# Two small projections by quarters of the columns, and another order of work at the start and the end, in a two-layer cross-attention on one core

### What does this kernel compute?

```
# layer 0: 16 heads of 16 channels, per batch
q, k, v = Wq @ x + bq, Wk @ ctx + bk, Wv @ ctx + bv
attn = softmax(q_h^T k_h / sqrt(16))                 # 512 x 512 for each head
mean, ex2 = attn @ v, attn @ v^2                     # moments, per head
std  = sqrt(relu(ex2 - mean^2))
x1   = instance_norm(x) * std + mean                 # 256 x 512
# layer 1: one head, 32 channels of q2 and k2
q2, k2, v2 = W1q @ x1 + b1q, W1k @ ctx + b1k, W1v @ ctx + b1v    # 32, 32, 256 rows x 512
out  = v2 @ softmax(q2^T k2)^T + x1
```

### Which lines change?

q2 and k2 are no longer made 96 rows at a time. Each of the four quarters of the columns (128 of 512) is projected with the 32 untiled columns of weights into its own 32 rows of PSUM. ScalarE rounds the 128 x 128 result, VectorE makes the rest, and both copy the four 32 x 128 pieces into the 96 rows: four copies on ScalarE and eight on VectorE for each of q2 and k2. At the start the rows of the first half of the first stack are loaded ahead of the weights of the later stages. At the end, the last batch has a table of its own (`AT_LAST`), its fillers take slots of the ring in place of `spare`, the root of the small statistics has an event of its own, and the last result is stored by halves. `UNITS` and `AT` have new values.

```diff
-UNITS = (2, 1, 2, 1, 2, 1, 1, 2, 1, 0, 1, 1, 1, 2, 1, 3, 0, 3, 1, 2, 2, 2)
+UNITS = (2, 1, 1, 2, 2, 1, 1, 2, 1, 0, 1, 1, 1, 2, 1, 3, 0, 3, 1, 2, 2, 2)
...
+AT_LAST = {
+    ("k2", 0): 25, ("v2", 0): 34, ("v2", 1): 35, ("q2", 0): 42, ("s2", 0): 42, ("s2", 1): 43, ("s2", 2): 44,
+    ("s2", 3): 45, ("t2", 0): 48, ("t2", 1): 49, ("o2", 0): 50, ("o2", 1): 56, "mask": 24, "x sums 0": 27,
+    "x sums 1": 28, "mean^2": 33, "sqrt": 33, "scale 0": 47, "result": 56, "mask x 0": 19, "mask x 1": 20,
+    "invert": 26, "stats": 27, "mean": 28, "ex2": 29, "var": 36, "x scale": 36, "x shift": 36, "x mask": 39,
+    "scale 1": 49, "gather dens": 23, "gather mean": 28, "gather ex2": 24, "store inv": 28, "load inv": 29,
+    "sqrt x": 33,
+}
...
+def home(b, kind, d, n):
+    return slot(kind, d, n)[:, 0, :] if b >= BATCHES else spare
...
             sp.wait_ge(wq_in, 32)
...
+            sp.wait_ge(consts, CONSTS[0])
+            sp.wait_ge(ones_made, ONES[0])
+            load_first(1, 0)
+            sp.wait_ge(mask_scaled, 1)
+            sp.dma_start(maskrow_dram, mask_f).then_inc(maskrow_out, 16)
+            load_first(1, 1)
+            load_first(0, 0)
+            sp.wait_ge(maskrow_out, 16)
+            load_mask_rows(0, 0, 0)
+            load_first(0, 1)
             for dst, src in ((wv_sb, wvT), (w1v_sb, w1vT), (w1q_sb, w1qT), (w1k_sb, w1kT)):
                 sp.dma_start(dst[:, :, :], src.rearrange("(c p) o -> p c o", p=P)).then_inc(weights_in, 16)
...
+            def project_quarters(dst, w, data):
+                for c in range(CH):
+                    for g in range(KB):
+                        last = nc.tensor.matmul(dst[D1 * g:D1 * g + D1, 0:P], w[:, c, :], data[:, c, g * P:g * P + P],
+                                                start=(c == 0), stop=(c == CH - 1))
+                return last
...
                 elif kind == "q2":
                     pe.wait_ge(*x1_made.after(d, 2))
-                    last = project(spare[0:P1, :], w1q_sb, slice(0, P1), x1)
+                    last = project_quarters(dst, w1q_sb, x1)
                 elif kind == "s2":
-                    pe.wait_ge(*q2_made.after(d, 1))
-                    pe.wait_ge(*k2_made.after(d, 1))
+                    pe.wait_ge(*q2_rows.after(d, 3 * KB))
+                    pe.wait_ge(*k2_rows.after(d, 3 * KB))
...
-                            nc.scalar.activation(q2[:, :], spare[0:P1, :], ACT.Identity, bias=b1q_sb[:, :])\
+                            nc.scalar.activation(q2_parts[:, 0, :], ps[:, 0:P], ACT.Identity, bias=b1q_sb[:, :])\
                                 .then_inc(q2_hi.sem, 1)
+                            act.wait_ge(*made["s2"].after(d - 1, KB))
+                            act.wait_ge(*q2_hi.after(d, 1))
+                            for g in range(KB):
+                                nc.scalar.activation(q2[0:D1, g * P:g * P + P],
+                                                     q2_parts[D1 * g:D1 * g + D1, 0, :].bitcast(fp32), ACT.Copy)\
+                                    .then_inc(q2_rows.sem, 1)
...
+            for half in range(CH):
+                act.wait_ge(*result_made.after(BATCHES - 1, half + 1))
+                act.dma_start(out[BATCHES - 1, half * P:half * P + P, :], x1[:, half, :]).then_inc(result_out.sem, 16)
...
-            def split_q2(d):
+            def split_q2(d, ps):
                 dve.wait_ge(*q2_hi.after(d, 1))
-                nc.vector.scalar_tensor_tensor(out=q2[64:96, :], in0=spare[64:96, :], scalar=b1q_sb[64:96, :],
-                                               in1=q2[64:96, :].bitcast(fp32), op0=ALU.add, op1=ALU.subtract)\
+                nc.vector.scalar_tensor_tensor(out=q2_parts[:, 1, :], in0=ps[:, 0:P], scalar=b1q_sb[:, :],
+                                               in1=q2_parts[:, 0, :].bitcast(fp32), op0=ALU.add, op1=ALU.subtract)\
                     .then_inc(q2_made.sem, 1)
+                dve.wait_ge(*made["s2"].after(d - 1, KB))
+                for g in range(KB):
+                    nc.vector.tensor_copy(out=q2[1 * D1:1 * D1 + D1, g * P:g * P + P],
+                                          in_=q2_parts[D1 * g:D1 * g + D1, 0, :].bitcast(fp32)).then_inc(q2_rows.sem, 1)
+                dve.wait_ge(*q2_made.after(d, 1))
+                for g in range(KB):
+                    nc.vector.tensor_copy(out=q2[2 * D1:2 * D1 + D1, g * P:g * P + P],
+                                          in_=q2_parts[D1 * g:D1 * g + D1, 1, :].bitcast(fp32)).then_inc(q2_rows.sem, 1)
```

More of the change, by code:

```diff
@@ L49 @@
 assert all(sum(_by.values()) == 4 * len(Q_PARTS) for _by in STACK_LOADS.values())
-assert all(AT[_e] >= AT["gather dens"] for _e in ("gather mean", "gather ex2"))
-assert all(AT[f"{_e} 0"] <= AT[f"{_e} 1"] for _e in ("mask x", "x sums"))
+assert all(_t[_e] >= _t["gather dens"] for _t in (AT, AT_LAST) for _e in ("gather mean", "gather ex2"))
+assert all(_t[f"{_e} 0"] <= _t[f"{_e} 1"] for _t in (AT, AT_LAST) for _e in ("mask x", "x sums"))
+assert all(_t[_e] < _t[_e[0], _e[1] + 1] for _t in (AT, AT_LAST) for _e in _t
+           if isinstance(_e, tuple) and (_e[0], _e[1] + 1) in _t)
@@ L77, with exists, when, due @@
 assert len(PAIR_END) == HALF
-FIRST, LAST = -2, B + 1
+BATCHES = B
+FIRST, LAST = -2, BATCHES + 1
+def exists(d):
+    return 0 <= d < BATCHES
 def behind(event, other):
     return -((AT[other] - AT[event]) // BLOCKS) - 1
[L86 to L93, removed]
+def when(event, d):
+    return AT_LAST[event] if d == BATCHES - 1 and event in AT_LAST else AT[event]
+def due(b, t, event):
+    for d in (b - AT[event] // BLOCKS, BATCHES - 1):
+        if exists(d) and divmod(when(event, d), BLOCKS) == (b - d, t):
+            return d
+    return None
@@ L94, in due, with due_at @@
+def due_at(b, t, block):
+    if t != block % BLOCKS:
         return None
-    d = b - when // BLOCKS
+    d = b - block // BLOCKS
     return d if exists(d) else None
[L99 to L107, removed]
-START = [("k", 0, 0), ("k", 0, 1), ("q", 0, 0), ("q", 0, 1)]
-SEQUENCE = START + in_order(JOBS)
-SPARE_SEQUENCE = [_job for _job in in_order(SPARE_JOBS) if _job not in START]
@@ L116, in due_at_start, with block_jobs, fillers @@
-def due_at_start(b, t):
-    kind, off, n = FILLERS[t]
-    return (kind, b + off, n) in START
+JOBS_BESIDE = [_job for _job in AT if isinstance(_job, tuple) and _job[0] not in ("t2", "shift")]
+def block_jobs(b, m):
+    if b >= BATCHES:
+        return [("t2", due(b, m, ("t2", n)), n) for n in range(2) if due(b, m, ("t2", n)) is not None]
+    return [(kind, b + off, n) for kind, off, n in BLOCK_JOBS[m] if exists(b + off)]
+def fillers(b, m):
+    jobs = [(kind, due(b, m, (kind, n)), n) for kind, n in JOBS_BESIDE if due(b, m, (kind, n)) is not None]
+    return [job for job in jobs if job not in START]
@@ new lines, in rests, with shifts @@
+def rests(b, m):
+    if b >= BATCHES or m not in O2_REST or not exists(b + O2_REST[m][0]):
+        return []
+    return [(b + O2_REST[m][0], O2_REST[m][1])]
+def shifts(b, m):
+    return [("shift", due(b, m, ("shift", n)), n) for n in range(2) if due(b, m, ("shift", n)) is not None]
+START = [("k", 0, 0), ("k", 0, 1), ("q", 0, 0), ("q", 0, 1)]
+SEQUENCE, SPARE_SEQUENCE = list(START), []
+for _b in range(FIRST, LAST + 1):
+    for _m in range(BLOCKS):
+        SEQUENCE += block_jobs(_b, _m) + (fillers(_b, _m) if _b >= BATCHES else []) + shifts(_b, _m)
+        SPARE_SEQUENCE += fillers(_b, _m) if _b < BATCHES else []
@@ L264, in _, with load_part, load_mask_rows, load_first @@
             sp.wait_ge(wq_in, 32)
+            def load_part(d, p, half, n, a, j):
+                stack, part = (q_stack, k_stack)[n][p], (Q_PARTS, K_PARTS)[n][j]
+                sp.wait_ge(*(rest_made if part else part1)[n].after(d, a + 1))
+                row, ch = STRIP * a + D * j, P // 2 * half
+                sp.dma_start(stack[row:row + D, 4 * half:4 * half + 4, :].bitcast(fp32),
+                             splits[n][ch:ch + P // 2, a, part, :].bitcast(fp32)).then_inc(stack_in[n][half].sem, 16)
+            def load_mask_rows(d, p, half):
+                for row in (ROW_MASK, STRIP + ROW_MASK):
+                    sp.dma_start(k_stack[p][row:row + 1, 4 * half:4 * half + 4, :].bitcast(fp32),
+                                 maskrow_dram[d:d + 1, :].unsqueeze(1).to_broadcast([1, HALF // 2, T]))\
+                        .then_inc(maskrow_in[half].sem, 16)
+            def load_first(n, part):
+                for a in range(2):
+                    for j in range(len(Q_PARTS)):
+                        if (Q_PARTS, K_PARTS)[n][j] == part:
+                            load_part(0, 0, 0, n, a, j)
+            sp.wait_ge(consts, CONSTS[0])
+            sp.sem_inc(turns, 1)
+            sp.wait_ge(ones_made, ONES[0])
[7 more added lines that the diff above has]
+            load_first(0, 1)
             for dst, src in ((wv_sb, wvT), (w1v_sb, w1vT), (w1q_sb, w1qT), (w1k_sb, w1kT)):
@@ L295, in load_stack @@
                         sp.sem_inc(turns, 1)
```

(132 more changed lines are left out.)

191 lines of the change are left out of this document (93 added, 98 removed).

### Where does the old version spend its time?

One profiled execution on the slowest core, in us unless ns is written; L12 is line 12 of the kernel. 1 busy time (PEld: TensorE's weight loads), 2 busy tenths in 40 slices (PEclk: granted clock), 3 DMA queues, 4 the chain that ended last, 5 costly groups with the idle time before them and its releaser, 6 DMA issues.

```text
span 1421.3 us, 16796 instructions
## 1 busy us (share of the span) xinstructions
PE 1336.8 (94%) x5600; PEld 513.5 (36%) x5600; DVE 910.9 (64%) x1062; ACT 916.6 (64%) x1298; POOL 167.2 (12%) x124
## 2 busy tenths in 40 slices
PE   4899899999999999999999999999999999999965
PEld 1323233433334343333434333333433333343322
DVE  4864666767766676776667677666767766676241
ACT  1256667676666767666676766667676666767742
POOL 5101111010111101011110101111110101000000
PEclk8689999999999999999999999999999999999986
DMA  8444535453444645354454534445453543622120
GB/s 149 93 88 116 114 98 124 124 102 102 120 96 113 127 120 105 99 124 91 113 123 124 105 100 121 95 115 128 117 110 95 126 90 103 127 75 80 46 85 15
DMA packets 95253, 149.21 MB, mean 105 GB/s; under 512 B 19872, under 2 KB 25008, under 8 KB 95168
## 3 DMA queue, kind: packets, MB, share of 16 engines
q1 hardware_dynamic: 66752, 96.76, 31.3%
q10 hardware_dynamic: 28416, 51.39, 12.3%
HBM read 70.46 MB, written 26.25 MB: 68 GB/s over the span
## 4 chain that ended last, share of the span: by engine, by line
PE 73%; DMA 9%; SPq 6%; ACT 5%; DVE 4%; issue 4%; ACTq 0%; DVEq 0%
PE att L540 26%; PE spare L425 10%; PE spare L452 9%; PE spare L446 9%; PE ring L527 9%; PE ring L512 8%; DMA k_stack<-split_k 7%; SPq L299 3%; ACT probs L589 2%; DVE row_max L882 2%; PE spare L488 1%; PE ring L463 1%; DVE stats L965 1%; SPq L342 1%; DMA q_stack<-split_q 1%
## 5 line engine op out<-in xcount | busy, mean ns | idle before, releaser
L882 DVE TENSOR_REDUCE row_max<-ring 128x2 f32<-128x1024 f32 x512 | 611.0, 1221 | 294.6 <-PE ring L527 289.9
L589 ACT ACTIVATE probs<-ring 128x1024 f32<-128x1024 f32 x512 | 506.0, 1022 | 140.6 <-PE ring L512 139.3
L540 PE MATMUL att<-probs,values 128*33 128x512 f32 x2048 | 507.6, 606 | 0.5
L527 PE MATMUL ring<-k_stack,q_stack 49*128 49x512 f32 x1024 | 232.3, 452 | 19.4 <-DMA q_stack<-split_q 9.5
L512 PE MATMUL ring<-q_stack,k_stack 51*128 51x512 f32 x1024 | 227.4, 442 | 7.9 <-DVE row_max L882 3.3
L540 PEld LDWEIGHTS att<-probs,values 128*33 128x33 f32 x2048 | 93.0, 110 | 233.1 <-issue 225.9
L527 PEld LDWEIGHTS ring<-k_stack,q_stack 49*128 49x128 f32 x1024 | 98.3, 189 | 134.1 <-issue 71.5
L512 PEld LDWEIGHTS ring<-q_stack,k_stack 51*128 51x128 f32 x1024 | 96.8, 186 | 132.1 <-issue 61.2
L452 PE MATMUL spare<-probs2T,values 128*128 128x512 f32 x256 | 127.2, 622 | 17.1 <-issue 15.4
L782 POOL TENSOR_TENSOR split_k<-split_k 128x512 fp32r<-128x512 f32 x32 | 40.6, 1270 | 618.9 <-ACT split_k L676 618.9
L674 ACT ACTIVATE split_q<-spare,bq_sb 128x512 fp32r<-128x512 f32 x30 | 20.6, 688 | 100.2 <-PE spare L425 100.2
(11 more groups left out here) (78 smaller groups left out, 995.1 us busy)
## 6 DMA issues: line engine op xcount, KB each, us to landing
k_stack<-split_k SPq DMA_DIRECT2D x192, 128.0 KB, 4.3
q_stack<-split_q SPq DMA_DIRECT2D x192, 128.0 KB, 3.6
moments_dram<-raw SPq DMA_DIRECT2D x256, 66.0 KB
xs<-x_dram ACTq DMA_DIRECT2D x32, 512.0 KB, 4.0
ctx_v<-ctx_dram ACTq DMA_DIRECT2D x32, 512.0 KB, 4.3
ctx_k<-ctx_dram ACTq DMA_DIRECT2D x16, 512.0 KB, 5.4
ex<-moments_dram SPq DMA_DIRECT2D x32, 256.0 KB
mean<-moments_dram SPq DMA_DIRECT2D x32, 256.0 KB
```

The costliest lines, as they stand in the source:

```text
L527: last = nc.tensor.matmul(ps[:, a, :], q_stack[o][rows, h, qb * P:qb * P + P], k_stack[o][rows, h, :], start=True, stop=True)
L540: last = nc.tensor.matmul(att[STRIP * a:STRIP * a + COLS, :], values[p][:, kb, HALF * a + h, :], probs[h % 2][:, kb, a, :], start=(kb == 0 ...
L589: nc.scalar.activation(probs[h % 2][:, kb, :, :], slot("st", b, t), ACT.Exp, scale=SCALE).then_inc(exp_done.sem, 1)
L882: nc.vector.reduce_max(row_max[:, t // 16, :, t % 16], slot("mx", d, t), axis=AX.X).then_inc(max_done.sem, 2)
```

### What were the times without the change?

| what | value |
|---|---|
| median of 3 runs | 1420.68 us (1418.14 to 1425.22) |
| time of the profiled execution | 1423.32 us |
| its span in the profile | 1421.3 us |
| PE busy | 1336.8 us, 94% |
| DVE busy | 910.9 us, 64% |
| ACT busy | 916.6 us, 64% |
| POOL busy | 167.2 us, 12% |
| chain that ended last | PE 73%, DMA 9%, SPq 6%, ACT 5%, DVE 4% |

### What did the forecast say?

TensorE, busy 545.4 of 560 us, was taken to bound the middle. Middle, start and end terms gave 1420.7 - 25 - 7 - 15 = about 1374 us, between 1352 and 1398 in 8 cases of 10.

### Did it help?

Faster: a run takes 2.3% less time than it did.

The changed kernel takes 1389.16 us (median of 4 runs, 1387.87 to 1389.93), the kernel before 1420.79 in the runs beside it: a ratio of 0.9773 with a 95% interval of 0.9747 to 0.9800, 31.6 us less. The profiled execution took 1388.53 us, with a span of 1386.7 us.

What follows compares the result with a forecast made beforehand.

Steps and rivals of the forecast that it cites:

- TensorE bounds the middle; what is taken off it comes off the time, as long as the other two keep up.: Middle: TensorE busy 545.4 of 560 us, VectorE and ScalarE near 68%; time taken off TensorE shortens the kernel.
- A projection falls from 1.9 to 1.0 us, 29 us in all.: Projections of q2 and k2 on TensorE: overlapping quarter tiles save 0.9 us each, 32 times, 29 us.
- The copies cost the ring 4 us.: Middle: added copies cost VectorE and ScalarE 1 to 2 us a batch, in bursts; 4 us given back.
- Middle: -25 us.: Middle batches: 29 us saved by shorter projections, 4 us given back for copies, so 25 us less.
- Start: -7 us.: Start: first stack's last rows, issued ahead of the weights, arrive 8 us earlier; most carries through, 7 us less.
- End: -15 us.: End: scores overlapping in ring slots about 4 us, reordered statistics 8, half stores and output slots 3; 15 us less.
- small tiles don't overlap: Projections stay 1.9 us or grow, copies hold the ring 3 us a batch: about 1447 us; chance of slower 0.03.

### Why was the prediction right in direction and too large?

The forecast was 1374 us, 47 us less than before; the kernel took 1389.2 us, 31.6 less. That is inside the stated range of 1352 to 1398 us. How near it lies is in part luck: a gain of the new tables that the forecast didn't have made up for some of what it had wrong on the copies.

**The main cause of the outcome.** The kernel got 31.6 us faster by its new order of work, and hardly by the projections that gave the change its name. With the wide projections put back, and the new start, tables and end kept, the kernel took 1393.8 us, still 27.9 us under the 1421.7 us of the kernel before, and 4.6 us over the changed kernel, a difference not clear of the noise. With the quarters alone in the kernel before it took 1419.4 against 1421.7 us, no measurable gain. By stages of the two profiles, the part ahead of the first q2 projection got 8.7 us shorter, the thirteen batches behind it 13.3 us, and the end 12.6 us. The quarters gave so little because the 24 copies a batch that they need cost the changed kernel 30.6 us (1358.5 us without them). The pieces depend on each other and don't add up exactly.

**"TensorE bounds the middle; what is taken off it comes off the time, as long as the other two keep up."** The first half held, the condition didn't. Both engines were about 68% busy before, and that mean said nothing about a burst. Only three ring slots lie between PE and them. With the copies PE waited 0.35 us a batch for a maximum that stood behind copies, and 0.41 us for an exponential behind others; without the copies both waits were gone.

**"A projection falls from 1.9 to 1.0 us, 29 us in all."** The mechanism was right, the size modest: it took 0.64 us, and without any row copies the changed kernel was 35.3 us faster than the one with wide projections (1358.5 against 1393.8 us); that counts the shorter first steps of ScalarE and VectorE too. The Trainium skill, TensorEngine Tiling, section Theoretical Speedup, gives up to four times where a dimension is 32 or less; the trace has 1.96 to 0.64 us, three times.

**"The copies cost the ring 4 us."** This is the step that failed. Leaving all 24 copies of every batch out took 30.6 us off the changed kernel, so they give back nearly all that the quarters save: 35.3 less 30.6 is the 4.6 us. The forecast had counted 1 to 2 us of added work a batch and given back 4 us in all, 0.25 us a batch. The work is 16 copies of 0.22 us on VectorE and 8 of 0.31 us on ScalarE, 6 us over both, less what the shorter first steps save; the net is 2.8 us on VectorE and 1.7 us on ScalarE a batch by the busy times of the 11 batches. Of 6 us of copies a batch, 1.6 us showed in the spacing of the batches (81.64 against 80.02 us). With VectorE's copies alone left out the kernel took 1372.9 us, so about half of the 30.6 us are VectorE's. The Trainium skill, VectorE: DVE Perf Modes, section The TRN2 errata — SBUF-src ops pay a fixed extra latency per instruction, says that VectorE and ScalarE instructions that read SBUF pay a fixed latency, one large tile once and many small ones each. The trace agrees in kind: four ScalarE copies of 128 columns take 1.31 us, where one step of 512 columns, out of PSUM, took 0.67 to 0.69; four VectorE copies take 0.96 us, where its wide step took 0.75.

**"Middle: -25 us."** The spacing of the batches fell from 82.74 to 81.64 us, 13.3 us over thirteen of them. Half of it came from the new tables, which the forecast had not counted at all: with the wide projections back, a batch took 82.20 us. And one of the two projections of a batch could save nothing in the old tables: with the quarters alone in the kernel before, PE came to the transposes 1.3 us sooner and waited 1.4 us a batch there for ScalarE to scale the probabilities. In the changed kernel, whose tables put other products ahead of that place, this wait is gone; one of 0.84 us for an exponential stands a little ahead of it instead, also with wide projections.

**"Start: -7 us."** The first maxima products came 6.9 us earlier (27.5 against 34.4 us), as forecast. But VectorE waited until 32.1 us for weights that it didn't need yet, so the line of maxima began only 3.4 us earlier. With that wait moved to its first use, the first maximum came at 29.0 us and the kernel took 1386.0 us, 3.1 less, which is not clear of the noise. By the first q2 projection the changed kernel was 8.7 us ahead, give or take the 2 us by which this varies; where it gained the rest was not tested.

**"End: -15 us."** The end got 12.6 us shorter, so the sum was near, but its largest term was not. From the projection of q2 to the last exponential of the scores it took 8.7 us where it had taken 14.5, 5.8 less (4 were forecast for the scores through the ring); the output behind that took 3.6 less (3 were forecast). The stretch from the last attend product to the projection of q2, for which the reordered statistics were to give 8 us, fell only from 32.6 to 31.0 us. The other 1.6 us lie ahead of the last attend product. The new order does gain there: with the old end put back the changed kernel took 1406.6 us, 17.5 more, and that stretch 38.0 us, 7.0 more. But it first has to make good 5.4 us that the same stretch lost by the rest of the change. The copies are part of that: the copies of k2's rows stand ahead of the reciprocal of the denominators on the chain that ends last, and without any copies the stretch took 28.2 us. With the quarters alone in the kernel before it took 34.1 us; that the rest comes from the new common table was not tested by itself. The copies also hold the scores of the last batch, which wait 2.9 us for q2's rows instead of 0.9.

**The strongest rival, "small tiles don't overlap",** was wrong in its first half: they overlap. Its second half, bursts of copies that hold the ring, is what happened, at 1.6 us a batch where it had 3.

### What carries over to other kernels?

Before you shorten a product on the busiest engine, write down what the other engines must do to put its output into the old shape, and look where in their order it falls. Where a small ring couples the engines, added work on partners that are 68% busy isn't free: here 6.0 us of copies a batch made it 1.6 us longer. Look also at what stands right behind the product that gets shorter, since a wait there can take the whole gain. A gain in the middle and one at the ends should be timed apart, since a change that does both at once shows neither; here start and end gave 21.3 of the 34.6 us between the two profiles. When a piece is put back into the changed kernel, compare the stage with the kernel before as well: the old end cost 17.5 us there, but the new one had gained 12.6. A wait on everything at the start of an engine's program may be worth moving to the first use (3.1 us here, not clear of the noise).

### What did the runs show of the hardware?

Four column tiles of 32 columns with fp32 operands overlap well: 16 records took 0.64 us at full clock, 0.58 us to the start of the next product, where the wide projection with as many columns in all (4 records of 512) took 1.96 us. At the end of the kernel, after 8.7 us without work for PE, the granted clock was 0.50, 1.2 of the 2.4 GHz, and the same projection took 1.08 us. A copy of 32 x 128 fp32 values between partition groups costs 0.22 us on VectorE and 0.31 us on ScalarE. A wait that the profile shows as 0.35 us cost PE 0.62 us, as the pairs of products around it lost their overlap; without the copies a batch had 0.80 us less idle time and also 0.82 us less busy time.
